# Ten full expert tiles chosen from the counts of six groups, and run between the last group's scatters

## The edit

After the sixth group is placed, VectorE picks the first ten full tiles of 128 rows from the counts so far (`fill_soon`) and writes their expert and first row. The expert loop starts with these ten once the scatters of groups 0 to 5 are in memory. GpSimd issues the last group's scatters with four sends between them, and the tables of the other tiles are made in steps inside the loop. `first`, `home` and `weight` are made by VectorE. The second product has one result bank in place of two; there are four output buffers in place of three; several buffers have other places.

```diff
@@ constants @@
+XBUFS, OBUFS = 4, 4
+SOON, SOON_G = 10, 5
 XNBUFS = 3
 assert MT <= P and N + P <= CAP
...
@@ buffers @@
+        take, at = carve(W, D_AT + 4 * XNBUFS * GT * XW)
+        O3 = [take([C], fp32) for _ in range(OBUFS - 1)] + [O_last]
+        Z1 = take([2, C], fp32)
+        Z3 = take([2, C], fp32)
...
@@ GpSimd @@
+                def scatter(g, j):
+                    rows = LAST if DG[g][0] + j == NT - 1 else P
+                    for k in range(2):
+                        nc.gpsimd.indirect_dma_start(
+                            out=xs[:, :], out_offset=bass.IndirectOffsetOnAxis(ap=slot_i[0:rows, g % XNBUFS, j, k:k + 1], axis=0),
+                            in_=xn[0:rows, g % XNBUFS, j, :], in_offset=None).then_inc(xn_sent[g % XNBUFS], 16)
+                def send(t):
+                    b, o = t % XBUFS, t % OBUFS
+                    pool.wait_ge(o_ready, t + 1)
+                    nc.gpsimd.indirect_dma_start(
+                        out=ys[:, :], out_offset=bass.IndirectOffsetOnAxis(ap=home[:, b:b + 1], axis=0),
+                        in_=O3[o], in_offset=None).then_inc(o_sent[o], 16)
+                for g in range(NDG - 1):
                     pool.wait_ge(slots_ready, g + 1)
-                    for j in range(n):
-                        rows = LAST if t + j == NT - 1 else P
-                        for k in range(2):
-                            nc.gpsimd.indirect_dma_start(
-                                out=xs[:, :], out_offset=bass.IndirectOffsetOnAxis(ap=slot_i[0:rows, g % XNBUFS, j, k:k + 1], axis=0),
-                                in_=xn[0:rows, g % XNBUFS, j, :], in_offset=None).then_inc(xn_sent[g % XNBUFS], 16)
-                pool.wait_ge(tables_out, 3)
-                def prepare(t):
-                    b = t % XBUFS
-                    pool.wait_ge(x3_in[b], 16 * (t // XBUFS + 1))
-                    if t >= XBUFS:
-                        pool.wait_ge(o_ready, t - XBUFS + 1)
-                        pool.wait_ge(o_sent[(t - XBUFS) % OBUFS], 16 * ((t - XBUFS) // OBUFS + 1))
-                    nc.gpsimd.tensor_scalar(first[:, b:b + 1], X3[:, b, C + 2:C + 3], et_bc[:, t:t + 1], None, ALU.is_equal
-                                            ).then_inc(first_ready, 1)
-                    pool.wait_ge(first_ready, t + 1)
-                    nc.gpsimd.tensor_scalar(home[:, b:b + 1], X3[:, b, C + 4:C + 5], first[:, b:b + 1], trash[:, t:t + 1],
-                                            ALU.subtract, ALU.min
-                                            ).then_inc(home_ready, 1)
-                    pool.wait_ge(home_ready, t + 1)
-                    pool.wait_ge(share_ready, t + 1)
-                    nc.gpsimd.tensor_scalar(weight[:, b:b + 1], first[:, b:b + 1], ratio[:, b:b + 1], share[:, b:b + 1],
-                                            ALU.max, ALU.mult).then_inc(weight_ready, 1)
-                    pool.wait_ge(weight_ready, t + 1)
+                    for j in range(DG[g][1]):
+                        scatter(g, j)
+                pool.wait_ge(slots_ready, NDG)
+                sent = 0
+                for j in range(DG[NDG - 1][1]):
+                    scatter(NDG - 1, j)
+                    if j >= 2:
+                        send(sent)
+                        sent += 1
...
-                def send(t):
-                    b, o = t % XBUFS, t % OBUFS
-                    pool.wait_ge(o_ready, t + 1)
-                    nc.gpsimd.indirect_dma_start(
-                        out=ys[:, :], out_offset=bass.IndirectOffsetOnAxis(ap=home[:, b:b + 1], axis=0),
-                        in_=O3[:, o, :], in_offset=None).then_inc(o_sent[o], 16)
-                prepare(0)
-                for t in range(MT):
-                    if t + 1 < MT:
-                        prepare(t + 1)
-                    if 8 <= t < 8 + NT:
-                        add_beta(t - 8)
+                for t in range(sent, MT):
+                    if 12 <= t < 12 + NT:
+                        add_beta(t - 12)
                     send(t)
@@ SyncE @@
-                sp.wait_ge(pads_ready, 1)
-                for e in range(E // 2):
-                    pad_row(sp, e)
-                sp.wait_ge(tables_out, 3)
+                sp.wait_ge(soon_out, 3)
+                sp.wait_ge(returned, len(CH))
+                sp.wait_ge(x_added, len(CH))
...
                 for t in range(W1BUFS):
                     load_w1(t)
-                for b in range(XNBUFS):
-                    sp.wait_ge(xn_sent[b], sends(max(g for g in range(NDG) if g % XNBUFS == b)))
-                sp.wait_ge(pads_in, 16 * (E + 1))
+                for g in range(SOON_G - XNBUFS + 1, SOON_G + 1):
+                    sp.wait_ge(xn_sent[g % XNBUFS], sends(g))
                 for t in range(XBUFS):
                     load(t)
+                sp.wait_ge(pads_ready, 1)
+                for e in range(4):
+                    pad_row(sp, e)
                 for t in range(MT):
                     if t + W1BUFS < MT:
                         sp.wait_ge(mm1_done, t + 1)
+                        if t + W1BUFS == SOON:
+                            sp.wait_ge(tables_out, 3)
                         load_w1(t + W1BUFS)
                     if t + XBUFS < MT:
                         sp.wait_ge(x_turned, t + 1)
                         sp.wait_ge(kept_ready, t + 1)
                         sp.wait_ge(home_ready, t + 1)
+                        if t + XBUFS == SOON:
+                            for b in range(XNBUFS):
+                                sp.wait_ge(xn_sent[b], sends(max(g for g in range(NDG) if g % XNBUFS == b)))
+                            sp.wait_ge(pads_in, 16 * (E + 1))
                         load(t + XBUFS)
+                    if t < 4:
+                        pad_row(sp, 4 + t)
@@ ScalarE @@
-                act.wait_ge(pads_ready, 1)
-                act.wait_ge(zrows_set, 3)
-                for e in range(E // 2, E):
-                    pad_row(act, e)
-                act.wait_ge(tables_out, 3)
+                act.activation(warm[:, 0:1], ones1[:, :], ACT.Exp).then_inc(warmed, 1)
+                act.wait_ge(soon_out, 3)
+                act.wait_ge(logits_done, NDG)
                 for t in range(MT):
+                    if t == SOON:
+                        act.wait_ge(tables_out, 3)
                     e = act.value_load(tile_e[0:1, t:t + 1], min_val=0, max_val=E - 1)
...
+                    if t < 4:
+                        act.wait_ge(pads_ready, 1)
+                        act.wait_ge(zrows_set, 3)
+                        pad_row(act, 8 + 2 * t)
+                        pad_row(act, 9 + 2 * t)
@@ TensorE @@
-                pe.wait_ge(tab_ready, 1)
-                nc.tensor.transpose(PS[0:1, 6, 0:P], et[:, 0:1], ident[:, :])
-                nc.tensor.transpose(PS[0:1, 6, P:2 * P], et[:, 1:2], ident[:, :])
-                nc.tensor.matmul(PS[:, 6, 2 * P:3 * P], onesb[:, :], et_diag[:, :], start=True, stop=True).then_inc(tab_turned, 1)
-                pe.wait_ge(tables_out, 3)
+                def turn_tables():
+                    pe.wait_ge(tab_ready, 1)
+                    nc.tensor.transpose(PS[0:1, 7, 0:P], et[:, 0:1], ident[:, :])
+                    nc.tensor.transpose(PS[0:1, 7, P:2 * P], et[:, 1:2], ident[:, :])
+                    nc.tensor.matmul(PS[:, 7, 2 * P:3 * P], onesb[:, :], et_diag[:, :], start=True, stop=True).then_inc(tab_turned, 1)
+                pe.wait_ge(soon_out, 3)
+                pe.wait_ge(affined, len(CH))
+                pe.wait_ge(x_added, len(CH))
...
-                    if t >= 2:
-                        pe.wait_ge(o_ready, t - 1)
+                    if t >= 1:
+                        pe.wait_ge(o_ready, t)
                     for j in range(4):
-                        last = nc.tensor.matmul(PS[:, 6 + u, 0:C], HT3[:, u, j, :], wt2(e * W2COLS, j),
+                        last = nc.tensor.matmul(PS[:, 6, 0:C], HT3[:, u, j, :], wt2(e * W2COLS, j),
                                                 start=(j == 0), stop=(j == 3))
...
+                        if t == SOON:
+                            pe.wait_ge(tables_out, 3)
                         e_down, e_next = e_next, expert_of(t)
                         down(t - 1, e_down)
+                    if t == 3:
+                        turn_tables()
                 down(MT - 1, e_next)
@@ VectorE @@
+                def cumulate():
...
+                    return cum[:, cur, :]
+                def fill_soon():
+                    link(nc.vector.tensor_tensor(p16[:, :], carry[:, :], ecap[:, :], ALU.subtract))
+                    link(nc.vector.tensor_copy(cnti[:, :], p16[:, :]))
+                    link(nc.vector.tensor_scalar(cnti[:, :], cnti[:, :], LO_BITS, None, ALU.logical_shift_right))
+                    link(nc.vector.tensor_copy(nt16[:, :], cnti[:, :]))
+                    full = cumulate()
```

(142 more changed lines are left out.)

18 lines of the change are left out of this document (removed).

## What the kernel has to compute

```python
gate_logits = x @ gate_w + gate_b                 # x: 6250 x 256
topk_vals, topk_idx = jax.lax.top_k(gate_logits, 2)
topk_w = jax.nn.softmax(topk_vals, axis=-1)
h = jax.nn.relu(jnp.einsum('bsh,ehf->bsef', x, w1) + b1)      # F = 512
expert_out = jnp.einsum('bsef,efh->bseh', h, w2) + b2
sel = jnp.take_along_axis(expert_out, topk_idx[:, :, :, None], axis=2)
y = x + jnp.sum(topk_w[..., None] * sel, axis=2)
out = (y - mean(y)) / jnp.sqrt(var(y) + EPS) * gamma + beta
```

## The kernel as it stood

| what | us |
|---|---|
| median of three runs (lowest to highest) | 955.16 (954.35 to 955.34) |
| profiled execution, its own time | 954.15 |
| its span in the profile | 952.4 |
| TensorE busy in the span | 767.0 (81%) |
| VectorE busy | 599.9 |
| GpSimd busy | 401.1 |
| last group's slot list written by VectorE | 408.3 |
| tables of expert tiles written | 415.2 |
| last send issued by GpSimd begins at | 878.3 |
| TensorE busy in 410 to 440 | 0.69 of 30 |
| granted TensorE clock in 380 to 440, of full speed | 0.50 |
| granted TensorE clock in 460 to 880, of full speed | 1.00 |

### Profiler output for the unedited kernel

The page is one execution under the profiler, slowest core; times in us unless marked ns, Lnnn a source line. Parts: engine busy times, 40 slices in busy tenths (PEclk is TensorE's granted clock), DMA queues, the critical chain, the costliest instruction groups (busy, mean ns, idle before and its releaser), DMA issues.

```text
span 952.4 us, 22198 instructions
## 1 busy us (share of the span) xinstructions
PE 767.0 (81%) x6539; PEld 670.8 (70%) x6539; DVE 599.9 (63%) x1488; ACT 460.0 (48%) x1160; POOL 401.1 (42%) x648
## 2 busy tenths in 40 slices
PE   3555978877768778700999999999999999998792
PEld 3454555555547777600999999999999999997672
DVE  6999899999826687530444444444444444444497
ACT  6970877877546676200344344343343343343243
POOL 9300000000003467774467777777555555555000
PEclk9999799999985776555999999999999999999896
DMA  9831444546064443384666766666667666662993
GB/s 274 234 98 42 149 138 149 160 156 189 24 204 183 130 127 136 108 221 135 180 221 207 222 207 211 219 208 213 215 211 213 214 210 217 210 210 94 350 324 133
DMA packets 88006, 174.90 MB, mean 184 GB/s; under 512 B 13068, under 2 KB 57023, under 8 KB 84797
## 3 DMA queue, kind: packets, MB, share of 16 engines
q1 hardware_dynamic: 74600, 143.83, 48.5%
q0 software_dynamic: 10512, 27.88, 8.6%
q10 hardware_dynamic: 2776, 1.77, 0.8%
HBM read 136.24 MB, written 37.20 MB: 182 GB/s over the span
## 4 chain that ended last, share of the span: by engine, by line
PE 53%; DVE 23%; issue 10%; POOL 7%; DMA 3%; ACT 2%; SPq 0%; POOLq 0%; DVEq 0%; ACTq 0%
PE PS L1210 21%; PE PS L1221 20%; DVE W L1270 10%; POOL xs L567 7%; DVE W L1297 3%; PE PS L1198 3%; DVE W L1338 3%; PE PS L1140 2%; DMA W<-ys 1%; DVE W L1576 1%; DVE W L1583 1%; PE PS L1116 1%; DVE W L1553 1%; PE PS L994 1%; DMA xs<-W,slot_i 1%
## 5 line engine op out<-in xcount | busy, mean ns | idle before, releaser
L1210 PEld LDWEIGHTS PS<-W 128*128 128x128 f32 x1808 | 221.1, 193 | 8.2 <-ACT W L923 2.4
L1210 PE MATMUL PS<-W 128*128 128x128 f32 x1808 | 222.0, 276 | 1.6 <-ACT W L923 1.6
L1221 PE MATMUL PS<-W 128*128 x904 | 213.7, 379 | 0.0
L1221 PEld LDWEIGHTS PS<-W 128*128 128x128 f32 x904 | 164.1, 191 | 17.5
L599 POOL DMA_INDIRECT ys<-W x113 | 122.1, 1081 | 117.8 <-DVE W L1534 77.6
L923 ACT ACTIVATE W<-PS 128x256 f32<-128x256 f32 x113 | 43.4, 384 | 252.3 <-PE PS L1198 252.3
L1270 DVE TENSOR_TENSOR W<-R,W 128x3136 bf16<-128x3136 bf16 (+1 forms) x104 | 157.0, 1565 | 0.5 <-PE PS L1010 0.3
L1506 DVE TENSOR_SCALAR W<-PS,b1T 128x128 f32<-128x128 f32 x226 | 68.9, 346 | 116.3 <-PE PS L1210 115.9
L567 POOL DMA_INDIRECT xs<-W,slot_i x98 | 97.7, 997 | 79.9 <-DVE slot_i L1436 51.3
L826 ACT ACTIVATE W<-PS 128x1024 f16<-128x1024 f32 x104 | 105.5, 1020 | 34.3 <-PE PS L1030 32.9
L556 POOL MEMSET R<- 128x261 f32 x1 | 0.3, 318 | 230.8 <-PEq L1072 230.8
(11 more groups left out here) (228 smaller groups left out, 1184.4 us busy)
## 6 DMA issues: line engine op xcount, KB each, us to landing
W<-in_L_ffn_w SPq DMA_DIRECT2D x129, 512.0 KB, 3.5
W<-key_rows SPq DMA_DIRECT2D x26, 784.0 KB
W<-xs SPq DMA_DIRECT2D x113, 130.5 KB, 2.6
W<-ys SPq DMA_DIRECT2D x4, 2048.0 KB, 13.8
XH<-in_x SPq DMA_DIRECT2D x6, 896.0 KB, 11.9
out<-W SPq DMA_DIRECT2D x4, 1024.0 KB, 4.8
W<-in_x SPq DMA_DIRECT2D x4, 896.0 KB, 6.1
W<-key_rows SPq DMA_DIRECT2D x52, 64.0 KB
```

The lines of the kernel that those rows point to most:

```text
L1210: last = nc.tensor.matmul(PS[:, 2 + 2 * u + j // 2, (j % 2) * P:(j % 2 + 1) * P], W1S[:, b, k, j * P:(j + 1) * P], XT3[:, u, k, :], start= ...
L1221: last = nc.tensor.matmul(PS[:, 6 + u, 0:C], HT3[:, u, j, :], wt2(e * W2COLS, j), start=(j == 0), stop=(j == 3))
```

## On the chip

New time over old: 0.9746, so faster.

The changed kernel takes 930.42 us, median of four runs (927.46 to 934.04), against 955.25 us (954.35 to 956.88) of the kernel before: ratio 0.9746, 95% interval 0.9711 to 0.9781, or 24.8 us less. The profiled execution took 929.78 us, its span is 928.0.

The account below looks back on a forecast made before the run. The prediction took GpSimd's scatters to bound the kernel where the change acts, and TensorE the expert loop behind, at 3.74 us a tile. About 8.5 tiles gained, 32 us, gave 955.2 - 32 = 923 us, range 914 to 936.

Parts of the forecast that it names:

- two landings: Before tile 0, the last needed scatter lands in 7.4 us or shorter; in the first tiles, a send lands in 2.6 us.
- GpSimd's chain of scatters: Ahead of tile 0: 26 scatters of 1.27 us, 33.0 us, move behind its start, which comes some 34 us sooner.
- The choice of tiles: Before the last group: about 25 small VectorE operations, about 5 us; last slot list moves to about 413, still in time.
- the landing of the send four tiles ahead: First expert tiles: a tile's number waits 2.6 us for that landing; tile 7 can be sent for only from about 447.
- About 8.5 tiles of lead: Expert loop: about 8.5 tiles done where there was none, at 3.74 us each, 32 us, some clock ramp lost.
- the single result bank: Steady expert loop: costs nothing, as the weighing ends 1.34 us before the next product starts.
- The way to the other side: Expert loop: operations moved to VectorE delay 113 tiles by 0.4 us, 45 us lost against 32, 968 us; chance slower 0.05.

## Afterwards

### Why the prediction was right, and which term missed

The main cause of the measured gain: the expert loop no longer waits for the last 26 scatters, and its first product starts at 413.6 us in place of 451.3, while each tile still takes TensorE 3.75 us. That is a lead of 37.7 us. The forecast was 923 us and the time is 930.42: the direction and the bound were right, and two landings were mis-sized, and their errors partly cancelled. By tile 6 the loop has lost 12.3 us of the lead, and 24.4 us arrive at the last stage; the medians differ by 24.8 us (955.25 to 930.42, ratio 0.9746, interval 0.9711 to 0.9781). With only the start of the loop and the sends put back behind all scatters, the kernel took 956.98 us, ratio 1.0019 (0.9997 to 1.0041): all of the gain is the early start, and none comes from the operations moved to VectorE, the fourth output buffer or the tables made in steps.

Point by point:

- **The bound was GpSimd's chain of scatters, 1.27 us each.** It held. Taking 26 of them from ahead of tile 0 gave a lead of 37.7 us, where I had some 34, 33.0 of it from the count of scatters. The landing was the mis-sized part: SyncE issued the first tile's load at 408.37, 2.3 us after the last scatter that it waits for had left GpSimd, and I had allowed 7.4 us. Against that the chain of scatters ran 1.2 us later in this execution. The larger lead is luck for the forecast: it hid 3.7 us of what the next terms lost.
- **The choice of tiles costs VectorE about 5 us but nothing on the path.** It held, with 6.3 us in place of 5: the last slot list was written at 414.6 in place of 408.3, and the last group's first scatter, at 424.1, did not wait for it.
- **A tile waits for the landing of the send four tiles ahead, 2.6 us.** The wait was named; its size missed, and its place. This is the term that failed. The forecast had tile 7 held, until about 447, by the fourth send, and about 2 us of lead lost. The run had tile 4's `home` held by the first send, and tile 7 ran at 453.1 without a wait, 3.75 us behind tile 6. I took the landing from the steady loop, where the DMA engines are busy 0.68 of the time. The first send fell between 432 and 440, where they are full (1.06 from 430 to 440), and landed after 8.14 us. VectorE waited 7.2 us for it and TensorE 6.95. The second product behind it ran at half clock, 3.74 us in place of 1.89. Between tiles 4 and 5 the lead fell from 34.4 to 25.4 us: 9.0 us, of which the wait is 6.95 and the half clock 1.85. The send also went out late: its tile was weighed at 425.4, and six of the last group's scatters stood ahead of it until 432.0.
- **About 8.5 tiles of lead, 32 us.** It was 25.4 / 3.74 = 6.8 tiles at tile 6. The difference is the term above and 3.3 us lost between tiles 0 and 4, where the forecast had nothing. The traces put TensorE's short waits there on the ReLU and the weighing. VectorE and ScalarE do these, beside steps of the tables and the issue of padding stores. No run parted these, but 2.8 of the 3.3 us are still lost in the kernel that has no padding stores in the loop and eight columns for `home` (below), and 1.6 in the one with the start put back.
- **The steady loop pays nothing for the single result bank.** It held: 3.75 us a tile after and 3.74 before, 0.4 us from tile 6 to the last tile together. At the last tile, with nothing else to compute, the second product waits 0.77 us for the bank. In the stall the bank is part of the path: the second product of tile 3 waited for the weighing of tile 2, which stood behind the held `home` and ended at 441.8. With two banks it would have had to wait only for the weighing of tile 1, which ended at 430.5. No run gave the second bank back with the early start, so what this would save is not known. The way to the other side, 0.4 us a tile from the operations on VectorE, is excluded by the same rows and by the kernel with the start put back, which keeps them all and takes 1.0019 of the time before.

What makes the first send land late is shown by six traces, one execution each. "Beside it" means in the same few microseconds; the DMA share is that of the time from issue to landing.

| kernel | scatters beside it | padding stores beside it | landing, us | DMA share |
|---|---|---|---|---|
| before | no | no | 2.5 | 0.67 |
| changed, padding moved behind the first send's landing | yes | no | 5.5 | 0.80 |
| changed, padding issued long before the loop | yes | no | 5.9 | 0.73 |
| changed, start put back | no | yes | 6.7 | 0.87 |
| changed | yes | yes | 8.1 | 1.04 |
| changed, first send issued four scatters sooner | yes | yes | 8.6 | 1.06 |

So neither the last scatters nor the padding alone makes the 8.1 us: either one makes it 5.5 to 6.7, and both together 8.1 to 8.6. Each row also has the loads of the first tiles and their weights beside it, and no run took these away. With the start put back the landing hardly matters, as that send goes out as soon as its tile is weighed: VectorE waited at most 1.6 us for a send.

What taking causes away brings: with the 2.1 MB of padding stores issued long before the loop, at rows fixed for this input, the loop lost 7.7 us by tile 6 in place of 12.3, though the median, 927.56 us, isn't clear of 930.42. With eight columns for `home` alone, so that VectorE doesn't wait for the send, it took 928.27 us: loads of tiles and weights landed after 10.1 and 10.8 us, and TensorE waited 4.1 us for tile loads. With both, TensorE was busy 18.3 us of the 20 between 420 and 440 (12.9 in the changed kernel), the loss by tile 6 was 2.9 us, and the kernel took 922.79 us, ratio 0.9681 (0.9656 to 0.9706), clear of the changed kernel. So most of the lost lead comes from two things: a buffer that returns only when a send has landed, and the padding that fills the DMA engines just then. With both out of the way the time is the forecast's 923, by a kernel that isn't the one forecast. Issuing the first send 5.2 us sooner, ahead of four of the six scatters, lowered the loss by tile 8 from 12.3 to 8.4 us and took 928.98 us, not clear of 930.42. Moving the padding to behind the first send's landing raised that loss to 15.8 us, as SyncE and ScalarE then spent 10.8 and 4.3 us on issuing it; the median was 935.89 us, its interval also overlaps.

The Trainium skill has, in "DMA: Bandwidth & Descriptors", section "Queues, rings and completion order", that the increment of a semaphore lands only after every earlier write of that DMA engine, across its queues. By that rule stores issued by SyncE and ScalarE delay the landing of GpSimd's send. This case's traces agree, by 8.1 against 5.9 us with and without them, but fuller DMA engines (a share of 1.04 against 0.73) could do the same, and no trace shows which store held it. In "Perfetto Trace Analysis", section "DMA Instruction — SWDGE (GPSIMD)", the Trainium skill says that the window of such an instruction ends with the making of its descriptors and not with the data's arrival. The rows agree: the send has 0.96 us on GpSimd and 8.14 us of landing.

### What to carry to other kernels

When work is pulled forward into a stretch where other traffic is finishing, take the duration of every wait in it from rows of that stretch. A landing of 2.6 us in the steady loop was 8.1 us beside the stores and loads that the first send now met, so an early start is worth its lead less what the first rounds lose on buffers that return by such an event. Count such a loss in the trace from a fixed point, here the first tile: two edits whose medians moved by 2 to 3 us, inside the noise, took 3.8 and 4.4 us off the loss counted so, and both together 9.4. Giving up a buffer that the steady loop doesn't need, as the second result bank here, can still put a wait on the path of a stall.

### What the runs showed of the hardware

- The padding store of 128 rows of 1,044 bytes takes 0.36 us of SyncE's queue when it is issued singly, between other instructions. Four in a row took SyncE 3.9 us (0.98 each) in the changed kernel. Eight in a row took SyncE 10.8 us (1.35 each) and four took ScalarE 4.3 us (1.06 each), with the DMA engines busy 0.85 from 430 to 450 and both engines issuing at once. Issued ahead of the first scatter, sixteen took SyncE 8.9 us (0.56 each):

```profile
271.46 8.91 SPq L666 DMA_DIRECT2D xs<-R  x16
```

  What sets the time of an issue is not shown.

- After 6.95 us without work TensorE ran the next second product in 3.74 us, the time of the 1.2 GHz level, and the first product behind it in 1.96 us, that of 2.4 GHz. The granted clock was 1.00 until 438, 0.50 from 439 to 445 and 1.00 again from 446. So the wait cost 1.85 us more than its own length.
- The same send of 128 rows landed after 2.5 us with the DMA engines busy 0.67, and after 5.5 to 8.6 us with them busy 0.73 to 1.06 (the table above).
- Runs of one kernel differ by several us: 927.5 to 934.0 us for the changed kernel (four runs), 951.9 to 961.4 with the start put back (ten), and 950.1 to 956.8 and 954.1 to 958.7 for the kernel before in two sets (eleven and thirteen). Traces of the changed kernel and of four variants (start put back, eight columns for `home` alone, sends earlier, padding later), whose instructions are the same until there, start the gate product of the sixth group at 367.3 to 375.0 us. The earliest of them had a granted clock of 0.78 from 250 to 350, the latest 0.68, and the changed kernel, at 370.0, had 0.73. A difference of 2 us between two single executions says nothing unless it is counted from the first tile.
